# Ranking a step later, the last weights loaded before the rows, and a shared last pair in a two-layer attention and expert kernel

**Trace summary.** How to read it: one execution, slowest core, us unless ns; L and a number is a source line. 1 busy time by engine, 2 the same in 40 slices (tenths; PEclk the granted TensorE clock), 3 DMA queues, 4 the chain that set the end, 5 groups by cost and what they waited for, 6 DMA issues and landing times.

```text
span 695.4 us, 13355 instructions
## 1 busy us (share of the span) xinstructions
PE 565.0 (81%) x3504; PEld 504.0 (72%) x3504; DVE 464.8 (67%) x1596; ACT 328.2 (47%) x756; POOL 302.0 (43%) x376
## 2 busy tenths in 40 slices
PE   2678987668979982469879889999699999999635
PEld 2556776546869881259768778888699999999634
DVE  3699998766545552888888687876656566566344
ACT  2678775222445551145545345555354554554440
POOL 4345435774144554124366777500045445445400
PEclk9998997569889997599998999999999999999959
DMA  7634700123464433710014236545244444434187
GB/s 235 209 110 127 220 1 32 70 83 114 131 214 126 155 124 121 257 61 0 1 48 138 94 134 218 174 119 160 61 124 129 144 130 132 147 124 133 68 334 285
DMA packets 57781, 91.96 MB, mean 132 GB/s; under 512 B 9328, under 2 KB 39984, under 8 KB 57712
## 3 DMA queue, kind: packets, MB, share of 16 engines
q1 hardware_dynamic: 46960, 61.35, 29.0%
q0 software_dynamic: 10752, 29.77, 11.2%
HBM read 54.90 MB, written 36.18 MB: 131 GB/s over the span
## 4 chain that ended last, share of the span: by engine, by line
PE 53%; DVE 21%; issue 8%; DMA 7%; ACT 5%; SPq 3%; POOL 3%; DVEq 0%; POOLq 0%; ACTq 0%
PE gu_bank L1543 7%; PE gu_bank L1544 7%; PE gu_bank L1545 7%; DMA yg<-y_rows 4%; PE bank L1838 4%; PE pair_bank L1543 4%; PE pair_bank L1545 3%; PE pair_bank L1544 3%; PE bank L1913 2%; PE bank L1543 2%; PE bank L1544 2%; PE bank L1545 2%; DVE w L1147 2%; DVE xn L986 2%; DVE x L1400 2%
## 5 line engine op out<-in xcount | busy, mean ns | idle before, releaser
L649 POOL DMA_INDIRECT y_rows<-ysb,dst x128 | 122.8, 959 | 197.4 <-ACT ysb L828 175.5
L626 POOL DMA_INDIRECT x_rows<-xn,xidx x96 | 97.8, 1018 | 27.4 <-issue 27.1
L1543 PE MATMUL gu_bank<-w,sx_hi 128*128 x256 | 86.3, 337 | 6.2 <-DVE sx_lo L1337 5.0
L1354 DVE TENSOR_TENSOR sT_lo<-bank,sT_hi 128x512 fp32r<-128x512 f32 (+1 forms) x64 | 37.8, 591 | 68.5 <-ACT sT_hi L835 68.5
L1544 PE MATMUL gu_bank<-w,sx_hi 128*128 x256 | 80.4, 314 | 0.0
L1545 PE MATMUL gu_bank<-w,sx_lo 128*128 x256 | 80.3, 314 | 0.0
L821 ACT ACTIVATE sgs<-gu_bank 128x352 f32<-128x352 f32 (+1 forms) x64 | 27.8, 434 | 77.0 <-PE gu_bank L1545 77.0
L597 POOL TENSOR_TENSOR rstd<-ve,mhalf 128x1 f32<-128x1 f32 x48 | 26.4, 556 | 82.0 <-DVE ve L979 82.0
L828 ACT ACTIVATE ysb<-pair_bank 128x512 f32<-128x512 f32 x64 | 38.3, 598 | 46.3 <-PE pair_bank L1898 32.4
L1543 PEld LDWEIGHTS gu_bank<-w,sx_hi 128*128 128x128 f32 x256 | 50.2, 196 | 7.5 <-issue 7.3
L1544 PEld LDWEIGHTS gu_bank<-w,sx_hi 128*128 128x128 f32 x256 | 50.4, 197 | 0.0
(11 more groups left out here) (299 smaller groups left out, 1725.6 us busy)
## 6 DMA issues: line engine op xcount, KB each, us to landing
xs<-x_rows SPq DMA_DIRECT2D x128, 132.0 KB
yg<-y_rows SPq DMA_DIRECT2D x24, 512.0 KB, 7.5
w_raw<-ffn_w SPq DMA_DIRECT2D x17, 384.0 KB, 3.6
raw<-ffn_w SPq DMA_DIRECT2D x22, 256.0 KB, 3.0
x_rows<-zeros SPq DMA_DIRECT2D x2, 2112.0 KB, 13.3
sh_raw<-ffn_w SPq DMA_DIRECT2D x6, 384.0 KB, 6.4
x<-x_in SPq DMA_DIRECT2D x4, 512.0 KB, 7.7
y_rows<-ysb,dst POOLq DMA_INDIRECT x128, 2.8
```

Of the source, the lines that this page charges most:

```text
L626: pool.indirect_dma_start(x_rows[n], bass.IndirectOffsetOnAxis(ap=xidx[n][:, b, j:j + 1], axis=0), xn[n][:, b, :], None).then_inc(sent_ok[ ...
L649: pool.indirect_dma_start(y_rows[n], bass.IndirectOffsetOnAxis(ap=dst[:, s:s + 1], axis=0), ysb[n][:, i % Y_BUFS[n], j * D:j * D + D], None)\
L1354: dve.tensor_tensor(sT_lo[n][:, i % 2, :], bank[4 + i % 2][:, 0:NH[n]], sT_hi[n][:, i % 2, :].bitcast(F32), ALU.subtract).then_inc(spa["hT ...
L1543: pe.matmul(to, w[0], xv[0], start=start, stop=False)
```

**Timings so far.**

| what | us |
|---|---|
| time, median of 3 runs (range) | 697.66 (695.52 to 698.43) |
| profiled execution: its time, its span | 697.59, 695.4 |
| TensorE (PE) / VectorE (DVE) / ScalarE (ACT) / GpSimd (POOL) busy in the span | 565.0 / 464.8 / 328.2 / 302.0 |

**Task.**

```python
x = x + tanh(g_xattn[0]) * latent_attention(layernorm(x), ctx)
x = x + tanh(g_ffn[0])   * moe_16_experts_top2(layernorm(x))      # and a shared expert
x = x + tanh(g_xattn[1]) * attention(layernorm(x), ctx, mask)     # 16 x 128 queries
# second mixture: 16 experts of width 176, top 4, and a shared expert of width 704
h      = layernorm(x)
probs  = softmax(h @ gate_w.T)
w, idx = top_k(probs, 4);  w = w / w.sum(-1)
shared = silu_mul(h @ shared_gate_up.T) @ shared_down.T * sigmoid(h @ shared_gate_vec.T)
sparse = sum over the 4 experts e of idx: w_e * (silu_mul(h @ w_gu[e].T) @ w_d[e].T)
x = x + tanh(g_ffn[1]) * (shared + sparse)
```

**Modification.** The second mixture's `rank`, `router_place` and scatters have a lag of 14 steps in place of 13; as the last rank no longer fits into the loop, TensorE and VectorE do it in the first unit behind the loop. The last two raw gate and up tiles are loaded before the wait for the scatters and before the first rows, in place of after them. Of the last pair of tiles, 14 is mixed by VectorE and 15 by TensorE; before, TensorE mixed both.

```diff
-        SUMMED = tuple(b for b in range(NB) if b // 2 % 2 == 1)
+        SUMMED = tuple(b for b in range(NB - 2) if b // 2 % 2 == 1) + (NB - 1,)
...
-        B_TURN3, B_LOGITS, B_RANK, B_SH = 10, 11, 13, 12
+        B_TURN3, B_LOGITS, B_RANK, B_SH = 10, 11, 14, 12
...
                     for i in range(3):
                         load_rows(1, i, first[i])
-                for p in GU_SPLIT.get(k, ()):
-                    load_gate_up(p)
+                if k < SH_STEPS[1]:
+                    for p in GU_SPLIT.get(k, ()):
+                        load_gate_up(p)
                 for p in DN_SPLIT.get(k, ()):
                     load_down(p)
+                if k == SH_STEPS[1] - 1:
+                    for p in GU_SPLIT[k + 1]:
+                        load_gate_up(p)
...
                     shared_add(1, k - 1)
+                if k == B_STEPS - B_UNITS:
+                    router_place(1)(NB - 1)
...
             for i in FINISHED:
-                if 2 * i not in SUMMED:
-                    mix(1, (2 * i, 2 * i + 1), range(TOPK[1]), lambda: dve.wait_ge(yg1_ok[i], 32))
-                else:
-                    rows = x[:, 2 * i:2 * i + 2, :].rearrange("p b d -> p (b d)")
-                    dve.wait_ge(summed, SUMMED.index(2 * i + 1) + 1)
-                    dve.tensor_tensor(rows, bank[i], rows, ALU.add).then_inc(mixed, 2)
+                by_dve = [b for b in (2 * i, 2 * i + 1) if b not in SUMMED]
+                by_pe = [b for b in (2 * i, 2 * i + 1) if b in SUMMED]
+                if by_dve:
+                    mix(1, by_dve, range(TOPK[1]), lambda: dve.wait_ge(yg1_ok[i], 32))
+                if by_pe:
+                    a, n = by_pe[0], len(by_pe)
+                    rows = x[:, a:a + n, :].rearrange("p b d -> p (b d)")
+                    dve.wait_ge(summed, SUMMED.index(by_pe[-1]) + 1)
+                    dve.tensor_tensor(rows, bank[i][:, a % 2 * D:a % 2 * D + n * D], rows, ALU.add)\
+                        .then_inc(mixed, n)
...
                 shared_gate_up(1, k)
+                if k == B_STEPS - B_UNITS:
+                    rank(1, rank1_bank_free)(NB - 1)
                 if k in TABLE:
                     TABLE[k](1)
```

**Forecast.** Three places, each bound by something else, with TensorE the limit from 410 to 480 and 492 to 648 us. Gains 3.5 + 1.0 + 1.1 + 2.1 = 7.7 us, so 690.0 us, range 686.5 to 694.3.

**After the run.** Run time went down by 1.4%.

The changed kernel takes 685.38 us (median of 4 runs, 684.8 to 685.47); the kernel before took 696.59 us beside it (4 runs, 694.26 to 698.43). The ratio is 0.9863, with a 95% interval of 0.9822 to 0.9905: 9.5 us faster (6.6 to 12.4). The two medians lie 11.2 us apart; the ratio, from the fast runs alone and with its interval, is what the text goes by. The profiled executions took 697.59 us before and 685.34 us after, with spans of 695.4 and 683.5 us, so the two traces have 11.9 us to account for.

What follows compares the result with a forecast made beforehand.

Steps and rivals of the forecast that it cites:

- the tail: After the last gathered rows: TensorE's 3.72 us for two tiles halves to 1.9 us, then a 0.4 us half add; gain 2.1 us.
- Ranks of blocks 2 and 3: TensorE's two waits for VectorE's one-hot sums at 385 and 407 us: 3.5 of 5.0 us gained.
- Ranks of blocks 0 and 1: TensorE's two earlier waits for one-hot sums, where VectorE, busy 35.5 of 40 us, sets the pace: 1.0 of 4.9 us gained.
- The last raw weights: Two loads issued ahead of 2.98 us of row loads come some 3 us earlier; down-projection weights then arrive last; gain 1.1 us.
- The other side: Later scatters hold ScalarE's conversions during TensorE's full stretch, some 8 us, cancelling the sum: about 698 us; slower given 0.03.

**Why the prediction was right in direction and short in size.**

**The outcome.** 690.0 us were forecast, 7.7 us faster, with a range of 686.5 to 694.3. Measured were 685.38 us, 1.1 us under that range; by the ratio to the kernel before, measured beside it, the gain is 9.5 us (6.6 to 12.4), which holds the forecast 7.7; off the 697.66 us that the forecast started from, that ratio gives 688.1 us, inside the range. The direction was right, and the largest term was sized at half of what the traces show. That the total came out near is in part luck: the largest term gave 3.4 us more than forecast, and the tail 1.3 to 1.5 us less.

**The main cause is the later lag of the ranks**, with which TensorE ranks the rows of each of the router's four blocks one step later. Alone it made the kernel 5.6 us faster (ratio 0.9919, 0.9877 to 0.9962); the change without it, the loads and the shared last pair, made it 3.2 us faster (0.9954, 0.9914 to 0.9993). These two intervals overlap; what decides is the stretch of the trace from the second to the seventh unit of the shared expert, 23.38 to 24.87 us in the three traces with the later lag and 30.21 to 31.75 us in the four with the waits left as they were. Before, TensorE stood in line for VectorE's one-hot sums of the same step. One step later the sums are long there. With GpSimd's scatters of the rows alone a step later there was no gain (1.0022, 0.9991 to 1.0052), so it is not GpSimd's order that counts. VectorE's placing of the rows moves with the rank, and was not moved alone.

**Ranks of blocks 2 and 3 (the later two): forecast 3.5 us, 6.9 us in the traces.** This is the term that was mis-sized. The prediction took less than the 5.0 us of waits, as TensorE would meet the other engines' chain. It did not: VectorE, busy for 12.2 of 20 us there, had room, and from the second to the seventh shared unit TensorE ran without a wait, 23.39 us in place of 30.56; 0.33 of these 7.17 us is the last rank itself, which now stands behind the seventh unit, so 6.86 us are gained up to the ninth. A wait also cost more than its length. After 3.17 us of idle TensorE the 512-column matmuls started 0.42 us apart in place of 0.23: the clock had fallen from its upper level, 2.4 GHz, to its lower, 1.2 GHz, and the granted clock was 0.84 over the next unit. With the idle time filled by matmuls that are thrown away, and nothing moved, the clock stayed at 1.00 and the stretch took 28.94 us: 1.6 us were the clock (1.3 to 2.8 us, taking each of the four traces with the waits unfilled). The 5.0 us of waits and these 1.6 make 6.6 of the 6.86. The Trainium skill, in "TensorE: Matmul & The Clock Gate", section "Part 1: The HAM clock gate", has the slow clock as the default that activity lifts, with two rates, 1.2 and 2.4 GHz. The trace agrees, with 0.42 and 0.23 us for 512 columns.

**Ranks of blocks 0 and 1 (the earlier two): forecast 1.0 us of 4.9 us of waits.** The reason held: VectorE, busy for 35.5 of 40 us, sets the pace there, and not TensorE. With these two ranks alone moved, the waits for the sums were gone, waits for `x` and `KT` grew from 1.2 to 2.5 us, and the kernel was not faster (1.0031, 1.0001 to 1.0062). In the traces the stretch from the attention's last keys (`KT`) to the first shared unit's gate is 0.6 to 1.8 us shorter where these ranks are moved, and there it took 37.74 to 37.75 us in four traces, whether TensorE's granted clock was 1.00 or 0.91 in it.

**The last raw weights, loaded ahead of the first rows: forecast 1.1 us, 0.9 to 2.2 us in the traces.** ScalarE's 2.46 us of waiting for them went, and as forecast the down-projection weights behind them became the last arrival: ScalarE waits 1.22 us for them. TensorE's wait ahead of the first routed product fell from 4.35 to 2.57 us.

**The tail, where VectorE takes over one tile of the last pair: forecast 2.1 us, 0.60 us between the two traces, and none of it left at the end of the span.** The forecast had half of TensorE's products take half the time, VectorE's four start beside them, and nothing change behind the last add. None of the three held throughout. TensorE's clock fell in the idle time ahead of them in this execution, and eight records took 3.46 us (0.43 each), where 16 had taken 3.72 (0.23 each). With that idle time filled they took 1.93 us. Even so the last add ended 3.32 us after the first product, against 4.52 before: VectorE was held by the add of an earlier pair and began its four products 0.94 us late, and they then end last (2.04 us). So up to the last add the shared pair is worth 1.2 to 1.4 us where the clock is up in both kernels. Behind it half of that is lost: the last two stores landed 1.9 to 2.4 us after their issue in the three traces with the shared pair, 1.7 to 1.8 in the five without, so that 0.6 to 0.8 us are left at the end of the span; why they land later was not tested. Where the clock fell in both the pair is worth more: in two traces of kernels with the old tail it had fallen, and 6.2 us passed up to the last add, against the 3.92 after the change.

**The other side** was that later scatters would hold ScalarE's conversions of the expert weights for some 8 us and so cancel the gain. A sign of it is there after the change, among ScalarE's waits from 380 to 470 us:

```profile
ACT w L911 <- PE pair_bank L1555: 1.8, 1, 1.8
ACT w L911 <- DMA x_rows<-xn,xidx: 1.5, 1, 1.5
```

The scatters hold ScalarE once, for 1.5 us; the kernel before has no such wait there. TensorE was busy for 30.00 of 30 us from 439 to 469 us all the same.

**What to carry to other kernels.**

In a software pipeline where engines take their work in order, look for the instruction that waits for a result of its own step: moved one step back it no longer waits, and everything behind it comes forward, if the engine that made it wait has room. Where it has room (here busy for 12.2 of 20 us), price such a wait by its length and by the matmuls behind it at the lower clock, not by a fraction of its length; where that engine sets the pace (35.5 of 40 us), it is worth little (0.6 to 1.8 us for 4.9). Where work of the last stage is shared between two engines, ask first what each is doing when the data lands, at which clock it starts, and what still has to be stored behind it.

**What the runs showed that was not expected.**

The clock after a short idle time is not the same from one execution to the next. Ahead of the last pair TensorE idled for 2.87 us in the trace before and kept a granted clock of 1.00; after 2.09, 2.53 and 2.17 us in three other traces it fell, and the 16 records of the old tail took 5.4 in place of 3.72 us, the eight of the new one 3.46 in place of 1.9. A 1.8 us wait for `prT` ahead of the second shared unit cost 1.5 us of clock with the lag alone (granted 0.77 behind it) and nothing after the whole change. The Trainium skill, in "TensorE: Matmul & The Clock Gate", section "Part 1: The HAM clock gate", describes a gate whose window runs free of the kernel's start, so that the point of a change varies from run to run. That fits these rows, but no run here shows it to be the reason.

The kernel before took 690.35 to 699.95 us in 29 of 31 runs and up to 702.36 in the other two, and in the traces the first half, the same code in all, ended anywhere from 328.2 to 335.1 us. Two microseconds in one place can be shown here only by intervals within a trace, not by the time.
